# Swapping work between VectorE and GpSimd in the prologue of a four-layer kernel: low-rank remainders for identities

### What is the reference?

```python
# layer 0: dense 512x512, bias, and a rank-16 pair A, B chosen by batch
x = x + (x @ W0.T + b0 + (x @ A0[id0].T) @ B0[id0].T)
# layer 1: a 512x512 matrix chosen by batch
x = x + x @ W1[id1].T
# layer 2: gate by the mean over the first `length` features, 5-tap convolution over tokens
x = x + x * sigmoid(conv5(masked_mean(x, length)))
# layer 3: like layer 0, with a scale by batch
x = x + (x @ W3.T + b3 + scale * (x @ A3[id3].T) @ B3[id3].T)
```

### What does the change do?

GpSimd no longer lowers A and B of layer 0. It adds the identities of w0, then of the first w1, then of w3, then of the other w1. VectorE no longer adds identities; it lowers A and B, in an order woven between x, the band matrix, h and w1. It lowers the first x1 chunks right behind the first w1, where four w3 identities stood in between, and the last three B of group one behind them. ScalarE raises the four A of group zero ahead of its four B, where it alternated.

```diff
--- before.py
+++ after.py
@@ -216,15 +216,10 @@
 
         @block.gpsimd
         def _(pool):
-            def lower_a0(b):
-                a_in = ab0_raw[b][:, A_COLS].rearrange("p (c r) -> p c r", c=C).unsqueeze(2).broadcast_to([P, C, 2, R])
-                pool.wait_ge(a0_hi_ready, b + 1)
-                nc.gpsimd.tensor_tensor(a0_cat[:, b, :, :, 1, :], a_in, a0_cat[:, b, :, :, 0, :].bitcast(F32), ALU.subtract).then_inc(a0_lo_ready, 1)
-
-            def lower_b0(b):
-                b_lo = b0_cat[0:G, b, :]
-                pool.wait_ge(b0_hi_ready, b + 1)
-                nc.gpsimd.tensor_tensor(b_lo, ab0_raw[b][0:G, B_COLS], b_lo.bitcast(F32), ALU.subtract).then_inc(b0_lo_ready, 1)
+            def add_identity(w_raw, c, loaded, done):
+                diagonal = w_raw[:, c, c * P:(c + 1) * P]
+                pool.wait_ge(loaded[c], DMA)
+                nc.gpsimd.tensor_tensor(diagonal, diagonal, identity, ALU.add).then_inc(done, 1)
 
             def split_a3(b):
                 a_in = ab3_raw[:, b % 2, A_COLS].rearrange("p (c r) -> p c r", c=C)
@@ -264,16 +259,11 @@
                            allow_small_or_imprecise_dtypes=True).then_inc(position_ready, 1)
             pool.wait_ge(zero_ready, 1)
             pool.wait_ge(identity_ready, 1)
-            for b in range(GROUP):
-                lower_a0(b)
-                lower_b0(b)
-            lower_a0(GROUP)
-            lower_b0(GROUP)
-            for b in range(GROUP + 1, B):
-                lower_a0(b)
+            for c in range(C):
+                add_identity(w0_raw, c, w0_loaded, w0_plus_i)
             add_identity_w1(0)
-            for b in range(GROUP + 1, B):
-                lower_b0(b)
+            for c in range(C):
+                add_identity(w3_raw, c, w3_loaded, w3_plus_i)
             add_identity_w1(1)
             split_a3(0)
             add_identity_w1(2)
@@ -376,7 +366,11 @@
                 raise_x(0, c)
             for c in range(C):
                 raise_x(1, c)
-            for b in range(B):
+            for b in range(GROUP):
+                raise_a0(b)
+            for b in range(GROUP):
+                raise_b0(b)
+            for b in range(GROUP, B):
                 raise_a0(b)
                 raise_b0(b)
             raise_h0(0)
@@ -417,10 +411,14 @@
                 dve.wait_ge(x_hi_ready, C * g + c + 1)
                 subtract(by_batch(x_lo[g], c), x_chunk(g, c), by_batch(x_hi[g], c)).then_inc(x_lo_ready, 1)
 
-            def add_identity(w_raw, c, loaded, done):
-                diagonal = w_raw[:, c, c * P:(c + 1) * P]
-                dve.wait_ge(loaded[c], DMA)
-                nc.vector.tensor_tensor(diagonal, diagonal, identity, ALU.add).then_inc(done, 1)
+            def lower_a0(b):
+                a_in = ab0_raw[b][:, A_COLS].rearrange("p (c r) -> p c r", c=C).unsqueeze(2).broadcast_to([P, C, 2, R])
+                dve.wait_ge(a0_hi_ready, b + 1)
+                subtract(a0_cat[:, b, :, :, 1, :], a_in, a0_cat[:, b, :, :, 0, :]).then_inc(a0_lo_ready, 1)
+
+            def lower_b0(b):
+                dve.wait_ge(b0_hi_ready, b + 1)
+                subtract(b0_cat[0:G, b, :], ab0_raw[b][0:G, B_COLS], b0_cat[0:G, b, :]).then_inc(b0_lo_ready, 1)
 
             def lower_w0(c):
                 dve.wait_ge(w0_hi_ready, c + 1)
@@ -488,25 +486,32 @@
 
             nc.vector.memset(zero[:, :], 0.0).then_inc(zero_ready, 1)
             nc.vector.memset(h0_cat[:, :].bitcast(F32), 0.0).then_inc(warm_up_ready, 1)
-            dve.wait_ge(identity_ready, 1)
-            for c in range(C):
-                add_identity(w0_raw, c, w0_loaded, w0_plus_i)
+            for c in range(C):
                 lower_x(0, c)
                 lower_w0(c)
             dve.wait_ge(taps_and_lengths_loaded, 2 * DMA)
             nc.vector.tensor_copy(length[:, :], length_int[:, :]).then_inc(length_ready, 1)
             for c in range(C):
                 lower_x(1, c)
+            for b in range(GROUP):
+                lower_a0(b)
             dve.wait_ge(length_ready, 1)
             nc.vector.reciprocal(inv_length[:, :], length[:, :]).then_inc(inv_length_ready, 1)
+            dve.wait_ge(identity_ready, 1)
             make_band()
+            for b in range(GROUP):
+                lower_b0(b)
+            lower_a0(GROUP)
+            lower_b0(GROUP)
+            for b in range(GROUP + 1, B):
+                lower_a0(b)
             lower_h0(0)
             for half in range(2):
                 lower_w1(0, half)
-            for c in range(C):
-                add_identity(w3_raw, c, w3_loaded, w3_plus_i)
             for oc in range(C):
                 lower_x1T(0, oc)
+            for b in range(GROUP + 1, B):
+                lower_b0(b)
             for c in range(C):
                 lower_w3(c)
             lower_w1(1, 0)
```

### Where does the old version spend its time?

One profiled execution on the slowest core, in us unless ns is written; L12 is line 12 of the kernel. 1 busy time (PEld: TensorE's weight loads), 2 busy tenths in 40 slices (PEclk: granted clock), 3 DMA queues, 4 the chain that ended last, 5 costly groups with the idle time before them and its releaser, 6 DMA issues.

```text
span 105.8 us, 1677 instructions
## 1 busy us (share of the span) xinstructions
PE 94.0 (89%) x514; PEld 77.0 (73%) x514; DVE 70.0 (66%) x108; ACT 54.4 (51%) x100; POOL 57.6 (55%) x74
## 2 busy tenths in 40 slices
PE   4999999968991079999999999999999999999970
PEld 3767888657980057989888888888888788888840
DVE  2153559993069999377998687787686877724530
ACT  2443479972095660059875465555854655516200
POOL 6600003999999970000799969759399380643100
PEclk9999999999999655999999999999999999999999
DMA  1989996888899999400040785774946024020022
GB/s 48 271 248 272 379 365 176 251 278 293 279 223 356 411 381 370 189 11 0 0 116 5 198 300 209 205 307 129 333 160 203 0 99 112 0 105 0 19 80 99
DMA packets 8942, 19.78 MB, mean 187 GB/s; under 512 B 998, under 2 KB 2278, under 8 KB 8934
## 3 DMA queue, kind: packets, MB, share of 16 engines
q1 hardware_dynamic: 8688, 19.54, 54.9%
q0 software_dynamic: 96, 0.01, 0.7%
q10 hardware_dynamic: 150, 0.13, 0.4%
HBM read 17.58 MB, written 2.10 MB: 186 GB/s over the span
## 4 chain that ended last, share of the span: by engine, by line
PE 61%; POOL 11%; DMA 8%; DVE 7%; SPq 4%; ACT 4%; issue 1%; DVEq 1%; POOLq 0%; ACTq 0%
DMA x_raw<-xT_dram 8%; PE bank L633 8%; PE bank L596 7%; PE bank L641 7%; PE bank L597 7%; PE bank L634 7%; PE bank L601 7%; POOL b_cat L227 6%; DVE w_lo L414 4%; POOL a_cat L222 4%; PE bank L656 4%; PE bank L611 3%; DVE w_raw L423 3%; ACT x_hi L297 3%; PE bank L558 2%; PE bank L570 2%
## 5 line engine op out<-in xcount | busy, mean ns | idle before, releaser
L248 POOL TENSOR_TENSOR b_cat<-ab_raw,b_cat 32x512 fp32r<-32x512 f32 x8 | 12.8, 1605 | 24.9 <-ACT b_cat L328 24.9
L414 DVE TENSOR_TENSOR x_lo<-x_raw,x_hi 128x512 fp32r<-128x512 f32 (+1 forms) x16 | 17.0, 1077 | 7.4 <-ACT x_hi L297 5.8
L414 DVE TENSOR_TENSOR w_lo<-w_raw,w_hi 128x512 fp32r<-128x512 f32 (+1 forms) x16 | 16.8, 1067 | 5.7 <-ACT w_hi L315 5.7
L633 PE MATMUL bank<-w_hi,x2T_hi 128*128 128x512 f32 x32 | 13.6, 426 | 0.0
L634 PE MATMUL bank<-w_lo,x2T_hi 128*128 128x512 f32 x32 | 12.6, 393 | 0.0
L558 PE MATMUL bank<-x_hi,w_hi 128*128 128x512 f32 x16 | 7.5, 470 | 5.7 <-DVE x1T_lo L447 5.6
L222 POOL TENSOR_TENSOR a_cat<-w_raw,a_cat 128x128 fp32r<-128x128 f32 x6 | 3.1, 534 | 13.2 <-ACT a_cat L319 13.2
L315 ACT CAST w_hi<-w_raw 128x1024 fp32r<-128x1024 f32 x8 | 8.3, 1048 | 3.5 <-POOL w_raw L254 3.5
L227 POOL TENSOR_TENSOR b_cat<-w_raw,b_cat 32x512 fp32r<-32x512 f32 x6 | 10.0, 1683 | 0.0
L362 ACT CAST x2T_hi<-bank 128x512 fp32r<-128x512 f32 x8 | 4.7, 589 | 8.5 <-PE bank L611 8.5
L641 PE MATMUL bank<-w_hi,x2T_lo 128*128 128x512 f32 x32 | 8.8, 396 | 0.0
(11 more groups left out here) (84 smaller groups left out, 238.2 us busy)
## 6 DMA issues: line engine op xcount, KB each, us to landing
w_raw<-w1T_dram SPq DMA_DIRECT2D x8, 512.0 KB, 5.8
x_raw<-w1T_dram SPq DMA_DIRECT2D x8, 512.0 KB, 5.9
ab_raw<-ab_dram SPq DMA_DIRECT2D x8, 288.5 KB, 4.6
out_dram<-w_raw SPq DMA_DIRECT2D x7, 256.0 KB, 2.0
w_raw<-ab_dram SPq DMA_DIRECT2D x6, 288.0 KB, 5.3
x_raw<-xT_dram SPq DMA_DIRECT2D x5, 256.0 KB, 8.7
w_raw<-w0T_dram SPq DMA_DIRECT2D x4, 256.0 KB, 5.9
w_raw<-w3T_dram SPq DMA_DIRECT2D x4, 256.0 KB, 5.2
```

The lines of the kernel that those rows point to most:

```text
L248: nc.gpsimd.tensor_tensor(b_lo, ab3_raw[0:G, b % 2, B_COLS], b_lo.bitcast(F32), ALU.subtract).then_inc(b3_lo_ready, 1)
L414: return nc.vector.tensor_tensor(out_, full, hi.bitcast(F32), ALU.subtract)
L633: nc.tensor.matmul(ps, hi[:, tokens(c)], w3_hi[:, c, :], start=(c == 0), stop=False)
```

### What were the times without the change?

| | |
|---|---|
| median of 3 runs | 107.39 us (106.6 to 107.9) |
| profiled execution | 107.36 us, span 105.8 us, mean granted clock 0.968 |
| TensorE busy | 94.0 us (89%) |
| VectorE busy | 70.0 us (66%) |
| ScalarE busy | 54.4 us (51%) |
| GpSimd busy | 57.6 us (55%) |
| DMA | 19.78 MB, mean 187 GB/s |
| a w1 half, issue to landing | 5.8 us median |

### What was expected?

The prediction took TensorE to bound the kernel nearly everywhere, except around 31.7 to 42.2 us. Removing 9.2 us against a new wait of about 1 us left 8.2 us of gain, hence 99.2 us, range 97.5 to 102.0.

### Did it help?

Faster: a run takes 7.6% less time than it did.

The changed kernel took 100.58 us, median of four runs from 99.0 to 104.46 us, against 107.5 us. Its executions fall in two groups, fast ones of 99.0 to 99.47 us and slow ones of 101.97 to 104.46 us with a lower mean granted clock, and the ratio to the kernel before, 0.924 (95% interval 0.916 to 0.932), is that of the fast ones. The profiled execution took 101.97 us, with a span of 100.4 us and a mean granted clock of 0.980, so a second trace of the same kernel, 98.87 us with a span of 97.3 us and a clock of 0.994, is read beside it.

The account below looks back on a forecast made before the run.

Parts of the forecast that it names:

- a wait of TensorE: Around 31.7 to 42.2 us: TensorE idles 5.6 us until VectorE has lowered the first x1 chunk; the change closes this.
- the half clock behind it: Layer 0's last column, after the idle time, runs 4.5 us at granted clock 0.51; about 2.2 us to be saved.
- The three terms of the sum: TensorE's 5.6 us of waiting, about 2.2 us of half clock and 1.4 us of waits for A: 9.2 us removed.
- VectorE's price for a B: VectorE lowers eight B at about 0.69 us each, the time of a subtraction of the same 32x512 shape.
- the forecast's way to no gain: If a B costs 1.68 us on VectorE, h and x1 come about 5 us later; time stays near 107 us.
- the new wait: Near 25 to 26 us, TensorE waits about 1 us for h of group zero, behind five B, eight A and the band.
- move as a block: The later stages, run by TensorE, should all shift together; no separate size was given.
- The subtracted term: About 1 us for TensorE's wait for h of group zero, taken from 9.2 us to leave 8.2 us.
- the long pause: TensorE's 5.6 us idle time before x1 in layer 0; without it the clock should stay up.

### Why was the prediction right?

The forecast was 99.2 us, from removing a wait of TensorE and the half clock behind it. The measured median was 100.58 us, and 99.12 us when the kernel was timed again; both lie inside the range of 97.5 to 102.0 us. Two executions of the changed kernel are read here: the first trace, of 101.97 us, and a second trace, of 98.87 us.

**The main cause: A and B of layer 0 left GpSimd.** The chain that ends with x1 of group zero ran 7.3 us earlier (29.63 instead of 36.93 us in the first trace). Of this, 2.9 us came from GpSimd reaching the first w1 when its load landed, since A and B no longer stood ahead of it. 1.35 us came from shorter subtractions on VectorE. The last 3.0 us were four w3 identities, which the forecast put down to their place alone. But 2.1 us of them were GpSimd's slowing of VectorE: in the kernel before, with only GpSimd's last three B lowerings moved away, they took 0.89 us, and the kernel took 104.0 us instead of 107.82. With only the order changed there, x1 ahead of the w3 identities, it took 104.31 us. With the w3 identities put back in their old place in the changed kernel, they cost 1.00 us and the time was 99.75 us, so 8.2 us of gain against 107.91 us of the kernel before needed no change of that order. VectorE's and ScalarE's other changes of order were not tested by themselves.

**The three terms of the sum held.** The forecast took 5.6 us of waiting for x1, 2.2 us of half clock and 1.4 us of waits for A as removed. TensorE's waits for x1 of group zero and for A are gone, and it was busy for all of 31.7 to 37.7 us at a granted clock of 1.00. TensorE's matmuls of B of group zero and of group one (start us, us), before

```profile
27.41 1.90 PE L580 MATMUL bank<-h_cat,b_cat 96*128 96x128 f32 x16
...
47.34 1.90 PE L580 MATMUL bank<-h_cat,b_cat 96*128 96x128 f32 x16
```

and in the second trace:

```profile
25.44 1.90 PE L585 MATMUL bank<-h_cat,b_cat 96*128 96x128 f32 x16
...
37.49 2.00 PE L585 MATMUL bank<-h_cat,b_cat 96*128 96x128 f32 x16
```

From one to the other it is 12.05 us instead of 19.93, 7.9 us less, where the forecast had 7.8. B of group zero began 2.0 us earlier, where the forecast had the 1.4 us for A; a wait of 0.5 us for x had gone too.

**VectorE's price for a B was right.** The forecast took 0.69 us from another subtraction of 32x512; three B took 1.88 us on VectorE, 0.63 us each, where GpSimd had taken 1.68 us on average. That closes the forecast's way to no gain.

**The step that failed is the new wait.** The forecast subtracted about 1 us for a wait for h of group zero, which VectorE was to lower near 26 us, behind five B, eight A and the band, while TensorE's second column ended near 25. TensorE did not stop there. In the second trace VectorE began to lower h at 23.44 us and the column ended at 25.44 us; in the first it was 24.96 and 26.96 us. VectorE was early because the work ahead of h had become shorter, above all four steps of the band, in the kernel before and in the first trace of the changed one:

```profile
20.68 3.49 DVE L486 SCALAR_TENSOR_TENSOR band<-identity_halo,conv_taps,band 128x128 f32<-128x128 f32 x4
...
18.75 1.51 DVE L484 SCALAR_TENSOR_TENSOR band<-identity_halo,conv_taps,band 128x128 f32<-128x128 f32 x4
```

They took 1.51 us, where they had taken 3.49 us beside GpSimd; the forecast had seen what GpSimd's work cost in its own queue and not what it cost VectorE. The wait came later, in the part that was to "move as a block": in the second trace B of group one began 9.85 us earlier than before, but the span was only 8.5 us shorter. GpSimd's identity of the second w1, 0.64 us of work, was stretched to 4.63 us in the first trace and 5.59 us in the second by VectorE's B and w3 subtractions. With VectorE held back there it took 0.65 us. TensorE waited 1.1 us in both traces, for h of group one in the first and for x1 of group one in the second. Holding VectorE back did not make the kernel faster, though: it took 100.79 us, with a wait of 2.4 us for x1 of group one. The subtracted term had the right size for the wrong wait, so part of the forecast's closeness is luck.

**What the clock adds.** The forecast expected the clock to stay up once the long pause was gone. In the execution of 101.97 us it was 0.50 from 42 to 45 us behind the 1.1 us wait, and four matmuls near 8 us took 1.70 us instead of 0.92 us, which began the second chunk of layer 0 at 11.31 instead of 9.69 us. The executions near 99 us have a mean granted clock of 0.994 to 1.0, those from 101.97 to 104.46 us one of 0.966 to 0.98. What makes the clock rise late or fall behind a wait in one execution and not in another is open. The length of the wait alone does not decide it: the granted clock stayed at 1.00 behind a wait of 1.05 us with one warm-up matmul less, and behind the 2.4 us with VectorE held back, but fell to 0.50 from 37 to 40 us behind a wait of 2.7 us with only the order changed. A pause of 0.20 us ahead of the first real matmul does not explain the late rise either. With one warm-up matmul less that pause was 0.89 us, the second chunk began at 9.81 us, and the kernel took 99.27 us; with the w3 identities put back it was under 0.1 us, and the second chunk began at 11.25 us.

### What carries over to other kernels?

Work on GpSimd has two prices: its place in GpSimd's queue, and what it does to VectorE's instructions beside it. The second is read by comparing the same VectorE instruction with GpSimd busy and with GpSimd quiet, before anything is moved. When elementwise work is swapped between the two, look for where the two engines will overlap afterwards, since the collision moves and can stretch a short instruction at the head of another chain.

### What did the runs show of the hardware?

VectorE's and GpSimd's elementwise instructions slowed each other, in both directions, when both inputs of VectorE's lay in SBUF. Beside GpSimd's B lowering, two 128x1024 subtractions took 4.03 us against 2.36 us with GpSimd quiet, and four 128x128 additions 3.01 against 0.89 us; beside VectorE's subtractions, a GpSimd addition of 128x256 took 4.63 or 5.59 us against 0.64 us. VectorE's x1 lowering, with one operand in PSUM, took 2.73 us for four in every trace, also with GpSimd at work. The Trainium skill, SBUF — State Buffer, section "Who interferes with whom", states that a VectorE instruction with two SBUF inputs contends with a GpSimd instruction that reads SBUF, and that one with at most one SBUF input, outside the modes that use two ports, does not; these traces agree, with the numbers above.

The spacing of matmuls told more of the clock at the start than the granted clock did. Between 8 and 10 us the first trace of the changed kernel has the clock at 1.00 in the windows, while its matmuls stand 0.43 us apart, as they do at 0.50 later on, and 0.23 us in the second trace.
